# A two-expert-path block on one core: the down projection in halves, POOL and ACT given part of the fused stage's vector work, and 16 shared chunks in the first fused stage

## The chip, the cores and the metric

One core of one Trainium2 chip runs the kernel. The metric is the device time of one execution in microseconds (us), the median of a few runs.

## The reference

The input has 32 sequences of 512 tokens with 256 features, 16,384 tokens in all. Everything is float32.

```
x = x + 0.5 * ffn(layernorm(x))
x = x + attention(layernorm(x))          # 16 heads, window 128
x = x + 0.5 * ffn(layernorm(x))

ffn(x):   shared = (silu(x @ sgw) * (x @ suw)) @ sdw          # 256 -> 512 -> 256, every token
          expert = argmax(x @ gate_w)                         # one of 32
          score  = sigmoid(max(x @ gate_w))
          routed = the expert's own silu-gated FFN on x * score
          return shared + routed
```

## The kernel before

The program runs in stages, one after the other. Each of the two FFNs (tags f1 and f2) has the same chain of stages, and attention (tag at) lies between the two.

1. **The fused stage** (`lead_ffn`, tags f1r and f2r). It normalises and routes all 32 chunks of 512 tokens, and computes the shared FFN of the first `lead` = 8 of them in the same loop. A group is one shared chunk and four routed chunks (`per` = 4). A group has four slots m, one for each 128 columns of the hidden layer. In a slot TensorE (PE) runs the gate and up matmuls (12 of 128x512, L518), then the logits of one chunk (16 small matmuls, L478), then the eight transposes of the next chunk (L468). In slot 0 it also runs the whole down projection of the group before (4 tiles of 128 tokens, 12 matmuls each, L494). Every matmul operand is split in a high and a low part and a product takes three matmuls.
2. **The places** (`places`, f1p and f2p): VectorE (DVE) works out where each token goes in the expert-sorted order.
3. **The shared stage with the scatter** (`shared_ffn`, f1s and f2s): the shared FFN of further chunks (24 in f1, 13 in f2). Beside it GpSimd (POOL) multiplies the normalised rows by the score, eight tiles of 128 rows at a time (`scale_rows`, L878), and sends each tile to its place with an indirect DMA (`send`, L885).
4. **The routed stage** (`routed_ffn`, f1e and f2e): the experts, tile by tile.
5. In f2 alone, a last shared stage (f2t): the remaining `LATE` = 11 chunks, with the routed results gathered back (indirect DMAs on POOL, L891), added on DVE (L968) and written out.

Who does what in the fused stage: DVE multiplies silu by up (`h`, L430), subtracts for the low part (`h_lo`, L432), computes the layernorm statistics (`norm`, L369 to L377), scales the chunk (`scale`, L386), does the arg-max and one-hot (`route`, L394 to L405), makes the low part of the transposed chunk (`low`, L412) and adds the down projection to the residual (`add`, L421). ACT computes silu, casts the high part of h (L348) and evicts the transposes (L336). POOL computes the reciprocal root (L298) and the high part of the transposed chunk (L306). SP issues the plain DMAs. In f1 SP also writes zeros over the expert-sorted buffer, 20 parts of 1 MB: one per group, and the other 12 with a 4 MB tail after the last group (`clear`, L258 and L288).

In the shared stages the down projection of chunk c-1 (`down`, L1034) lies whole in slot 0 of chunk c, and the transposes of chunk c+1 (`turn`, L1022) in slot 2; DVE's low part of them (`lo_of`, L955) follows there. A PSUM bank of the down projection is free again when DVE's `add` (L980) has read it:

```
for j in range(J):
    if positive(J * c + j - 1):
        pe.wait_ge(y_ok, J * c + j - 1)
```

All engines run their programs in order and wait on semaphores; a wait holds up everything behind it on that engine.

Of the kernel before, what the change touches and what calls it, by code (L numbers as in the profile page):

```python
# [20 lines left out]
P = 128  # L21
# [4 lines left out]
LATE = 11  # L26
# [62 lines left out]
def lead_ffn(nc, s, tag, x_d, xn_d, y_d, per, lead, gate_w, shared_w, sw_hi, sw_lo, onehot, top_logit, ident, fill):  # L89
# [3 lines left out]
    with ExitStack() as ctx:  # L93
# [12 lines left out]
        assert per * lead == s.NCH and per in (2, 4) and lead % 2 == 0  # L106
        ORDER = [(-1, 1)] + [(i, k) for i in range(lead) for k in range(per) if (i, k) != (lead - 1, 1)]

        def exists(i, k):
            return 0 <= k < per and (not isinstance(i, int) or (i, k) in ORDER)  # L110

        def seq(i, k):

            return ORDER.index((i, k)) if isinstance(i, int) else 1 + per * i + k

        def side(i, k):

            return seq(i, k) % 2 if isinstance(i, int) else (1 + k) % 2

        def pair(i, k):  # L120

            return seq(i, k) // 2 if isinstance(i, int) else per // 2 * i + (1 + k) // 2

        def away(i, k, n):

            if isinstance(i, int):
                at = ORDER.index((i, k)) + n
                return ORDER[at] if 0 <= at < len(ORDER) else None
            return i + (k + n) // per, (k + n) % per

        def chunk_of(i, k):
            return i + 1 if k == 1 else lead + (per - 1) * i + k - (k > 1)

        def turned_at(i, m):
            return (i, m) if exists(i, m) else None

        def routed_at(i, m):
            at = (i, m - 1) if m else (i - 1, 3)
            return at if exists(*at) else None

        def scaled_at(i, m):
            at = (i, m + 1) if m < 3 else (i + 1, 0)
            return at if exists(*at) else None

        def normed_at(i, m):
            at = (i, m + 2) if m < 2 else (i + 1, m - 2)
            return at if exists(*at) else None

        LG_BANK = {2: {0: 0, 1: 1}, 4: {3: 0, 0: 1, 1: 0, 2: 1}}[per]

        def lg_bank(i, k):
            return 0 if isinstance(i, int) and i == -1 else LG_BANK[k]
# [5 lines left out]
        x = [sb(f"x{u}", [P, J, D]) for u in range(2)]  # L158
# [30 lines left out]
        x_in = [sem(f"x_in{u}") for u in range(2)]  # L189
# [23 lines left out]
        o_ps = sem("o_ps")  # L213
        y_ok = sem("y_ok")
# [9 lines left out]
        def each_group(eng, body):  # L224

            for i in range(4):
                body(i, i % 2, i // 2)
            with eng.Fori(2, lead // 2 - 1) as i:
                for v in range(2):
                    body(2 * i + v, v, i)  # L230
            for v in range(2):
                body(lead - 2 + v, v, lead // 2 - 1)

        with nc.Block() as block:
            @block.sync
            def _(sp):
                def load_x(i, k):
                    sp.dma_start(x[side(i, k)][:], chunk(x_v, chunk_of(i, k))).then_inc(x_in[side(i, k)], 16)
# [4 lines left out]
                def pass_on(i, k):  # L243
# [3 lines left out]
                    ahead = away(i, k, 2)  # L247
# [3 lines left out]
                def store(c, u):  # L251
                    sp.wait_ge(y_ok, J * c + J)
                    sp.dma_start(chunk(y_v, c), y[u][:]).then_inc(y_out[u], 16)

                def clear(i):
                    rows, _, zeros, filled = fill
                    part = rows.rearrange("(g p r) d -> g p r d", g=s.PARTS, p=P)
                    sp.dma_start(part[ds(i, 1)].rearrange("o p r d -> (o p) r d"),  # L258
                                 zeros[:].unsqueeze(1).broadcast_to([P, part.shape[2], D])).then_inc(filled, 16)

                def body(i, v, w):
                    for k in range(per):
                        if exists(i, k):
                            pass_on(i, k)
                        if k == 1:
                            if positive(i):
                                store(i - 1, 1 - v)
                                if exists(i, 1):
                                    load_added(i + 1, 1 - v)
                            if fill:  # L270
                                clear(i)

                load_x(-1, 1)
                load_x(0, 0)
# [3 lines left out]
                pass_on(-1, 1)  # L278
                for u in range(2):
                    load_added(u, u)  # L280
                each_group(sp, body)
                store(lead - 1, 1)
                if fill:
                    for i in range(lead, s.PARTS):
                        clear(i)
                    _, tail, zeros, filled = fill
                    tail = tail.rearrange("(p r) d -> p r d", p=P)
                    sp.dma_start(tail, zeros[:].unsqueeze(1).broadcast_to([P, tail.shape[1], D])).then_inc(filled, 16)  # L288
                for u in range(2):
# [4 lines left out]
            def _(pool):  # L294
                def root(i, k):
                    u = side(i, k)
                    pool.wait_ge(vare_ok, seq(i, k) + 1)
                    pool.tensor_tensor(rstd[u][:], vare[u][:], neg_half[:], ALU.pow).then_inc(rstd_ok, 1)  # L298

                def high(i, c, v):  # L300
# [5 lines left out]
                    pool.tensor_scalar(xT_hi[v][:], xT[side(i, 1)][:], 1.0, 0.0, ALU.mult, ALU.add).then_inc(hi_ok, 1)  # L306

                def body(i, v, w):
                    for m in range(KI):
# [3 lines left out]
                        if at:  # L313
                            root(*at)
# [1964 lines left out]
```

## Time and profile before

| | us |
|---|---|
| median of 3 runs (5031.85 to 5053.57) | 5043.78 |
| the profiled execution | 5041.98 |
| its span in the trace | 5040.4 |

Busy time of the engines in stretches of the profiled execution (the granted clock is a share of full speed):

| stretch, us | what | length | PE | DVE | ACT | POOL | PE clock |
|---|---|---|---|---|---|---|---|
| 61 to 287 | fused stage f1r | 226 | 195 | 174 | 59 | 31 | 0.95 |
| 302 to 380 | zeros, places f1p | 78 | 6 | 42 | 2 | 0.3 | 0.54 |
| 400 to 840 | shared stage f1s | 440 | 419 | 215 | 132 | 180 | 0.99 |
| 3420 to 3680 | fused stage f2r | 260 | 224 | 200 | 67 | 36 | 0.94 |
| 3696 to 3746 | places f2p | 50 | 7 | 44 | 2 | 0.3 | 0.59 |
| 3765 to 4000 | shared stage f2s | 235 | 220 | 117 | 70 | 148 | 0.99 |
| 4000 to 4041 | end of f2s | 41 | 8 | 5 | 1 | 28 | 0.65 |
| 4830 to 5020 | last stage f2t | 190 | 174 | 109 | 54 | 122 | 0.98 |

Matmuls overlap one another in the record, so the time that PE needs for a piece of work is read from the start of one matmul to the start of another, not from the busy time.

### The profile page before, as it was taken

To read this page: it belongs to the slowest core of one execution; us is meant where nothing else is said; L and a number is where in the kernel's file an instruction comes from. 1 tells how busy PE (TensorE), PEld (TensorE's weight loads), DVE (VectorE), ACT (ScalarE), POOL (GpSimd) and SP (SyncE) were. 2 spreads that over 40 slices of the span, in tenths; PEclk is the share of its full clock that TensorE was granted. 3 is DMA by queue.
4 is the path that set the end of the run, shared out by engine and by line. 5 is a ranking of instruction groups with operands and counts; after the bars stand their busy time and mean duration, and the time that the engine had idled before them with its cause. 6 is when DMAs were issued, how large, how long until landed. Compare 5 with 4: busy or idle time off the path is not lost. (4 is left out here: it accounts for less than half of the span.)

```text
span 5040.4 us, 100176 instructions
## 1 busy us (share of the span) xinstructions
PE 4479.6 (89%) x27996; PEld 3593.7 (71%) x27997; DVE 2873.8 (57%) x8507; ACT 1956.7 (39%) x3968; POOL 2270.9 (45%) x2189
## 2 busy tenths in 40 slices
PE   7838997999996899999999999988859779999988
PEld 6737886888885566666666666657747668888877
DVE  7754443333333777777777777767765423333345
ACT  2202232333332455555555555552212223333322
POOL 1104433455554454554554554531116654555355
PEclk9969999999998999999999999998979989999999
DMA  5555444333332555455454554534526433333276
GB/s 188 180 179 171 149 155 133 116 124 121 127 128 71 160 149 150 145 148 150 145 145 144 148 150 139 154 102 149 155 87 200 163 125 125 129 116 128 88 228 221
DMA packets 532109, 729.10 MB, mean 145 GB/s; under 512 B 43633, under 2 KB 391281, under 8 KB 531825
## 3 DMA queue, kind: packets, MB, share of 16 engines
q1 hardware_dynamic: 479600, 558.30, 36.4%
q0 software_dynamic: 52224, 167.82, 10.2%
q8 instruction: 81, 1.33, 0.1%
q14 instruction: 204, 1.66, 0.1%
HBM read 431.29 MB, written 292.55 MB: 144 GB/s over the span
## 5 line engine op out<-in xcount | busy, mean ns | idle before, releaser
L1949 DVE CUSTOM_DVE_ANT_0 at_masked<-at_psS,at_beyond 128x256 f32<-128x256 f32 (+1 forms) x2048 | 909.9, 485 | 328.9 <-PE at_psS L2070 305.4
L1830 ACT ACTIVATE at_probT<-at_psT 128x384 f32<-128x384 f32 x1024 | 453.9, 491 | 267.9 <-PE at_psT L2088 234.9
L2070 PE MATMUL at_psS<-at_k_st,at_q_st 96*128 96x256 f32 (+1 forms) x2048 | 485.9, 320 | 7.3 <-DMA at_q_st<-stack_d 4.4
L1827 ACT ACTIVATE at_probT<-at_psT 128x512 f32<-128x512 f32 x512 | 305.9, 598 | 459.9 <-PE at_psT L2085 459.9
L1757 POOL TENSOR_SCALAR_AFFINE_SELECT at_probT<-at_probT 128x512 f32<-128x512 f32 x384 | 246.3, 641 | 472.1 <-ACT at_probT L1830 370.8
L2070 PEld LDWEIGHTS at_psS<-at_k_st,at_q_st 96*128 96x128 f32 x2048 | 393.0, 196 | 44.8 <-DVE at_nmax L1949 11.3
L2088 PE MATMUL at_psT<-at_q_st,at_k_st 98*128 98x384 f32 x1024 | 392.4, 384 | 30.5 <-ACT at_probT L1830 29.6
L2100 PE MATMUL at_psC<-at_probT,at_v_col 128*32 128x256 f32 (+1 forms) x4096 | 388.6, 451 | 4.5 <-POOL at_probT L1757 0.6
L1761 POOL TENSOR_SCALAR_AFFINE_SELECT at_probT<-at_probT 128x512 f32<-128x512 f32 x384 | 243.9, 635 | 243.4 <-ACT at_probT L1827 243.4
L2088 PEld LDWEIGHTS at_psT<-at_q_st,at_k_st 98*128 98x128 f32 x1024 | 204.4, 200 | 108.1 <-ACT at_probT L1830 97.9
L2085 PE MATMUL at_psT<-at_q_st,at_k_st 98*128 98x512 f32 x512 | 245.7, 481 | 21.2 <-DMA at_q_st<-at_mT_lo 20.2
L1266 DVE TENSOR_TENSOR f2e_h<-f2e_act_g,f2e_psU 128x512 f32<-128x512 f32 x148 | 101.9, 688 | 249.1 <-PE f2e_psU L1314 249.1
L1270 DVE TENSOR_TENSOR f2e_hT_lo<-f2e_psH,f2e_hT_hi 128x512 fp32r<-128x512 f32 x148 | 102.4, 692 | 241.8 <-ACT f2e_hT_hi L1219 241.8
L1266 DVE TENSOR_TENSOR f1e_h<-f1e_act_g,f1e_psU 128x512 f32<-128x512 f32 x144 | 99.1, 688 | 243.0 <-PE f1e_psU L1314 243.0
L2085 PEld LDWEIGHTS at_psT<-at_q_st,at_k_st 98*128 98x128 f32 x512 | 96.9, 190 | 193.8 <-ACT at_probT L1827 153.8
L1270 DVE TENSOR_TENSOR f1e_hT_lo<-f1e_psH,f1e_hT_hi 128x512 fp32r<-128x512 f32 x144 | 99.6, 692 | 237.2 <-ACT f1e_hT_hi L1219 237.2
L1184 POOL TENSOR_TENSOR f1e_w_lo<-f1e_raw,f1e_w_hi 128x3072 fp32r<-128x3072 f32 x32 | 218.2, 6817 | 2.8
L1184 POOL TENSOR_TENSOR f2e_w_lo<-f2e_raw,f2e_w_hi 128x3072 fp32r<-128x3072 f32 x32 | 218.1, 6816 | 2.8
L1182 POOL TENSOR_SCALAR f2e_w_hi<-f2e_raw 128x3072 fp32r<-128x3072 f32 x32 | 88.8, 2774 | 289.4 <-PE f2e_psO L1334 285.3
L1182 POOL TENSOR_SCALAR f1e_w_hi<-f1e_raw 128x3072 fp32r<-128x3072 f32 x32 | 88.8, 2774 | 277.6 <-PE f1e_psO L1334 273.6
L1334 PE MATMUL f2e_psO<-f2e_w_hi,f2e_hT_hi 128*128 x592 | 179.0, 302 | 2.2 <-DVE f2e_hT_lo L1270 2.2
L1334 PE MATMUL f1e_psO<-f1e_w_hi,f1e_hT_hi 128*128 x576 | 174.2, 303 | 1.7 <-DVE f1e_hT_lo L1270 1.7
(427 smaller groups left out, 13736.5 us busy)
## 6 DMA issues: line engine op xcount, KB each, us to landing
stack_d<-at_pr_hi SPq DMA_DIRECT2D x128, 512.0 KB, 2.8
at_k_st<-stack_d SPq DMA_DIRECT2D x128, 384.0 KB, 4.2
at_q_st<-stack_d SPq DMA_DIRECT2D x256, 192.0 KB, 4.9
stack_d<-at_pr_lo SPq DMA_DIRECT2D x128, 256.0 KB, 3.1
grouped_d<-zeros SPq DMA_DIRECT2D x20, 1024.0 KB, 9.8
f2e_x<-grouped_d SPq DMA_DIRECT2D x148, 128.0 KB, 2.1
routed_d<-f2e_o SPq DMA_DIRECT2D x148, 128.0 KB, 1.7
f1e_x<-grouped_d SPq DMA_DIRECT2D x144, 128.0 KB, 2.1
```

The costliest lines, as they stand in the source:

```text
L1184: pool.tensor_tensor(w_lo[:, v * WN:(v + 1) * WN], raw[v][:], hi.bitcast(F32), ALU.subtract).then_inc(split_ok, 1)
L1270: dve.tensor_tensor(hT_lo[u % 2][:], psH[:], hT_hi[u % 2][:].bitcast(F32), ALU.subtract).then_inc(hlo_ok, 1)
L1334: last = pe.matmul(psO[u % 2][:, 0:D], hT[u % 2][:, k * P:(k + 1) * P], w[:, ds(slot * WN + (WD + k * D), D)], start=(g == 0), stop=(g == ...
L1757: pool.affine_select(out=left, in_=left, compare_op=ALU.is_ge, fill=0.0, base=P - WINDOW, pattern=[[0, QUAD], [1, P]], channel_multiplier= ...
L1761: pool.affine_select(out=right, in_=right, compare_op=ALU.is_ge, fill=0.0, base=WINDOW - P, pattern=[[0, QUAD], [-1, P]], channel_multipli ...
L1827: act.activation(probT[t][:, 2 * i:2 * i + 2, 0:2 * P], bank[:].rearrange("p (h q) -> p h q", h=2), ACT.Exp).then_inc(ex_ok, 1)
L1830: act.activation(probT[t][:, i, :], bank[:, 0:3 * P], ACT.Exp).then_inc(ex_ok, 1)
L1949: last = dve.tensor_tensor_reduce(masked[(S_AT[t] + i) % S_BANKS][:, n * 2 * P:n * 2 * P + w].rearrange("p (a c) -> p a c", c=P), psS[(S_A ...
L2070: last = pe.matmul(psS[(S_AT[t] + i) % S_BANKS][:, n * 2 * P:n * 2 * P + w], q_st[g][0:ROWS, head, t * P:(t + 1) * P], k_st[g][0:ROWS, hea ...
L2085: pe.matmul(out[:].rearrange("p (h q) -> p h q", h=2), left, q_st[g][0:ROWS_MAX, 2 * i:2 * i + 2, qs], start=True, stop=True).then_inc(t_p ...
L2088: pe.matmul(out[:, 0:w], left, q_st[g][0:ROWS_MAX, i, qs], start=True, stop=True).then_inc(t_ps, 1)
L2100: last = pe.matmul(psC[i * VW:(i + 1) * VW, FIRST[t] * P:FIRST[t] * P + w], v_col[v][:, t, QUAD * g + i, :], probT[t][:, i, 0:w], start=(t ...
```

## The change

- **Fused stage, down projection.** Its four tiles j are computed two in slot 1 and two in slot 2, where all four were in slot 0. ACT now evicts each tile with a factor 0.5 (`half`), and POOL adds the residual to the whole chunk in one instruction (`add`); DVE's four adds go.
- **Fused stage, other vector work.** POOL now also does `scale` (four 128x256 instructions behind the root) and the low part of the transposed chunk (`halves`, high and low). DVE keeps h, h_lo, norm and route; route moves between h and h_lo, two slots behind the transposes. The transposes come ahead of the logits in a slot, and x has a ring of four buffers.
- **Fused stage, zeros.** One part is cleared in each group; the parts that are left over and the 4 MB tail are issued ahead of the first group.
- **Shared stages.** `down` puts tiles 0 and 1 in slot 0, 2 and 3 in slot 1; the transposes of the next chunk and their high and low parts move from slot 2 to slot 1, ahead of tiles 2 and 3. In f2t the adds of other chunks move from slot 1 to 2.
- **Scatter.** ACT scales the rows, one 128x256 tile at a time, spread over the slots of the first SENDING chunks (14 in f1, 11 in f2); POOL only sends.
- **Shares.** In f1 `lead` goes from 8 to 16 (a group then has two routed chunks) and the shared stage from 24 chunks to 16. In f2 `lead` stays 8, LATE goes from 11 to 12 and the shared stage from 13 to 12.

The diff, cut to its core:

```diff
-LATE = 11
+LATE = 12
...
+        RING = 4
+        PER_GROUP = s.PARTS // lead
+        DOWN_AT = {1: (0, 1), 2: (2, 3)}
+        DOWN_BANK = [0, 1, 1, 0]
...
             @block.sync
+                def body(i):
+                    for m in range(KI):
+                        at = at_slot(i, m + 2)
+                        if at:
+                            pass_on(*at)
+                        if fill:
+                            for n in range(m * PER_GROUP // KI, (m + 1) * PER_GROUP // KI):
+                                clear(PER_GROUP * i[0] + n)
+                    if not first(i):
+                        store(group(i, -1))
...
             @block.gpsimd
+                def scale(i, k):
+                    u, n, un = seq(i, k), side(i, k), side(i, k, RING)
+                    pool.wait_ge(vare_ok, u + 1)
+                    pool.tensor_tensor(rstd[n][:], vare[n][:], neg_half[:], ALU.pow).then_inc(rstd_ok, 1)
+                    pool.wait_ge(rstd_ok, u + 1)
+                    if positive(uses(i, k)):
+                        pool.wait_ge(xn_out[n], 16 * uses(i, k))
+                        pool.wait_ge(t_ok, u - 1)
+                    hold(pool, pool_passed)
+                    for j in range(J):
+                        last = pool.tensor_scalar(xn[n][:, j, :], x[un][:, j, :], mv[n][:, j, 0:1], rstd[n][:, j:j + 1],
+                                                  ALU.subtract, ALU.mult)
+                    last.then_inc(xn_ok, 1)
...
+                    pool.wait_ge(hi_ok, c + 1)
+                    pool.tensor_tensor(xT_lo[v][:], xT[side(i, 1)][:], xT_hi[v][:].bitcast(F32), ALU.subtract).then_inc(lo_ok, 1)
+
+                def add(i):
+                    c, u, w = i
+                    pool.wait_ge(xa_in[u], 16 * w + 16)
+                    pool.wait_ge(half_ok, J * c + J)
+                    pool.tensor_tensor(y[u][:], y[u][:], xa[u][:], ALU.add).then_inc(y_ok, 1)
...
             @block.scalar
+                def half(i, j):
+                    c, u, w = i
+                    act.wait_ge(o_ps, J * c + j + 1)
+                    if j == 0 and positive(w):
+                        act.wait_ge(y_out[u], 16 * w)
+                    act.mul(y[u][:, j, :], psO[DOWN_BANK[j]][:, 0:D], 0.5).then_inc(half_ok, 1)
...
             (shared stages)
+        DOWN_AT = {0: (0, 1), 1: (2, 3)}
+        SENDING = min(count - 1, 14)
...
+                def scale_row(t):
+                    u, i = t // GT % 2, t // GT // 2
+                    if t % GT == 0:
+                        act.wait_ge(source_in[u], 16 * i + 16)
+                        if i:
+                            act.wait_ge(sent[u], 16 * GT * i)
+                    act.mul(scaled[u][:, t % GT, :], source[u][:, t % GT, :], scatter[1][:, t:t + 1]).then_inc(scaled_ok, 1)
...
-                        if m == KI - 2 and not is_last(c):
+                        if m == 1 and not is_last(c):
                             hi_of(c + 1, 1 - u)
+                        if scatter:
+                            for t in rows_at(KI * c + m):
+                                scale_row(t)
...
-        lead = s.NCH // 4
+        lead = s.NCH // 2 if out_d is None else s.NCH // 4
```

## Rows read from the trace of the kernel before

**Rows 1.** By tile, gate matmuls of four stages; count: ns min/median/max, first to last start.
```profile
L518 PE MATMUL f1r_psG<-f1r_xT_hi,f_sw_hi x64: 392/476/797, 21.3 to 280.6; 128*128 128x512 f32 x64
...
L1049 PE MATMUL f1s_psG<-f1s_xT_hi,f_sw_hi x192: 389/395/794, 390.9 to 841.1; 128*128 128x512 f32 x192
...
L1049 PE MATMUL f2s_psG<-f2s_xT_hi,f_sw_hi x104: 389/395/794, 3753.9 to 3998.7; 128*128 128x512 f32 x104
...
L1049 PE MATMUL f2t_psG<-f2t_xT_hi,f_sw_hi x88: 389/395/793, 4812.7 to 5021.5; 128*128 128x512 f32 x88
```

**Rows 2.** Timeline of PE, one group of the fused stage; start, length in us.
```profile
120.03 0.39 PE L494 MATMUL f1r_psO<-f_sw_hi,f1r_h_hi 128*128 128x256 f32 x1 [1.42 <-DVE f1r_h_lo L432]
...
121.45 0.28 PE L494 MATMUL f1r_psO<-f_sw_hi,f1r_h_lo 128*128 128x256 f32 x1
...
145.03 0.48 PE L518 MATMUL f1r_psG<-f1r_xT_hi,f_sw_hi 128*128 128x512 f32 x1
...
147.92 1.87 PE L478 MATMUL f1r_psO<-f1r_gw,f1r_xT 128*128 128x32 f32 x16
149.62 1.07 PE L468 MATMUL f1r_psT<-ident,f1r_xn 128*128 128x128 f32 x8
150.45 0.48 PE L518 MATMUL f1r_psG<-f1r_xT_hi,f_sw_hi 128*128 128x512 f32 x1
...
154.91 0.39 PE L494 MATMUL f1r_psO<-f_sw_hi,f1r_h_hi 128*128 128x256 f32 x1 [1.40 <-DVE f1r_h_lo L432]
```

**Rows 3.** Timeline of DVE in slot 1 of the same group.
```profile
137.34 0.69 DVE L430 TENSOR_TENSOR f1r_h<-f1r_act_g,f1r_psU 128x512 f32<-128x512 f32 x1
...
139.32 1.38 DVE L386 TENSOR_SCALAR f1r_xn<-f1r_x,f1r_mv,f1r_rstd 128x256 f32<-128x256 f32 x4
140.61 0.28 DVE L394 TENSOR_REDUCE f1r_mx<-f1r_psO 128x4 f32<-128x128 f32 x1
...
142.11 1.40 DVE L369 BATCH_NORM_STATS2 f1r_stats<-f1r_x 128x6 f32<-128x256 f32 x4
...
144.17 0.69 DVE L430 TENSOR_TENSOR f1r_h<-f1r_act_g,f1r_psU 128x512 f32<-128x512 f32 x1
```

**Rows 4.** Waits of PE, f1r from 25 to 287 us, then f2t: total, times, longest.
```profile
PE f1r_psO L494 <- DVE f1r_y L421: 23.8, 7, 3.9
...
PE f2t_psG L1049 <- DVE f2t_xT_lo L955: 18.3, 11, 2.5
```

**Rows 5.** Timeline around the end of the fused stage, in f1 and in f2.
```profile
300.33 30.97 SPq L258 DMA_DIRECT2D grouped_d<-zeros  x12
...
335.57 1.28 ACT L633 ACT_TABLE_LOAD   x1 [47.68 <-PEq L80]
...
3694.39 0.38 SPq L253 DMA_DIRECT2D y_d<-f2r_y  x1
3698.47 1.28 ACT L633 ACT_TABLE_LOAD   x1 [17.70 <-PEq L80]
```

**Rows 6.** Timeline at the end of f2s: DVE's last add, POOL's last send, f2e's first load.
```profile
4011.54 0.42 DVE L980 SCALAR_TENSOR_TENSOR f2s_y<-f2s_psO,f2s_x 128x256 f32<-128x256 f32 x1 [1.01 <-PE f2s_psO L1034]
...
4036.05 0.96 POOL L885 DMA_INDIRECT grouped_d<-f2s_scaled,place  x1 [0.30 <-issue]
4040.86 1.78 SPq L1141 DMA_DIRECT2D f2e_x<-grouped_d  x4
```

**Rows 7.** Groups by line, whole program: count, busy us, mean ns, idle before.
```profile
L1184 POOL TENSOR_TENSOR f1e_w_lo<-f1e_raw,f1e_w_hi 128x3072 fp32r<-128x3072 f32 x32 | 218.2, 6817 | 2.8
...
L1182 POOL TENSOR_SCALAR f1e_w_hi<-f1e_raw 128x3072 fp32r<-128x3072 f32 x32 | 88.8, 2774 | 277.6 <-PE f1e_psO L1334 273.6 <-DMA f1e_raw<-in_routed_down_w 4.0
...
L1225 ACT ACTIVATE f1e_o<-f1e_psO 128x256 f32<-128x256 f32 x144 | 55.3, 384 | 165.8 <-PE f1e_psO L1334 165.8
```

**Rows 8.** Timeline in f1s: a POOL multiply and a DVE subtraction that meet.
```profile
426.11 3.60 POOL L878 TENSOR_TENSOR f1s_scaled<-f1s_source,f_score 128x2048 f32<-128x2048 f32 x1 [15.48 <-DMA f1s_source<-xn_d]
...
427.91 2.36 DVE L992 TENSOR_TENSOR f1s_h_lo<-f1s_h,f1s_h_hi 128x512 fp32r<-128x512 f32 x1 [0.69 <-ACT f1s_h_hi L943]
```

More of the change, by code:

```diff
@@ new lines, in at_slot, with later @@
+        def at_slot(i, n):
+            at = group(i, n // KI), n % KI
+            return at if exists(*at) else None
+        def later(i, k, n):
+            ahead = seq(i, k) + n
+            if not isinstance(ahead, int):
+                g = 1 + per * i[1] + k + n - 1
+                return (i[0] - i[1] + g // per, g // per % 2, i[2] + g // per // 2), g % per
+            if ahead >= s.NCH:
+                return None
+            if ahead == 0:
+                return START, 1
+            g, m = (ahead - 1) // per, (ahead - 1) % per
+            if g == LAST and m >= 1:
+                m += 1
+            return (g, g % 2, g // 2), m
@@ L256, in clear @@
+                def clear(n):
                     rows, _, zeros, filled = fill
                     part = rows.rearrange("(g p r) d -> g p r d", g=s.PARTS, p=P)
-                    sp.dma_start(part[ds(i, 1)].rearrange("o p r d -> (o p) r d"),
+                    sp.dma_start(part[ds(n, 1)].rearrange("o p r d -> (o p) r d"),
                                  zeros[:].unsqueeze(1).broadcast_to([P, part.shape[2], D])).then_inc(filled, 16)
[L261 to L271, printed above, removed]
@@ L275, in _ @@
+                load_x(START, 1)
+                for n in range(1, 3):
+                    load_x(*later(START, 1, n))
                 sp.dma_start(gw[:], gate_w.rearrange("(k p) e -> p k e", p=P)).then_inc(gw_in, 16)
@@ new lines, in down @@
+                    bank_free(bank)
+                    js = slice(j * P, (j + 1) * P)
+                    g = 0
+                    for k in range(KI):
+                        for t, w in ((h_hi, sw_hi), (h_hi, sw_lo), (h_lo, sw_hi)):
+                            last = pe.matmul(psO[bank][:, 0:D], t[u][:, k, js], w[2][:, k, :], start=(g == 0),
+                                             stop=(g == 3 * KI - 1))
+                            g += 1
+                    last.then_inc(o_ps, 1)
@@ new lines, in down, with body @@
+                    former[bank] = (half_ok, J * c + j + 1)
+                def body(i):
+                    c, v, _ = i
+                    if not first(i):
+                        back = group(i, -1)
+                        for bank, k in ((0, 2), (1, 1)) if per == 4 else ((0, 0), (1, 1)):
+                            former[bank] = (lg_ok, seq(back, k) + 1)
+                        if per == 2:
+                            former[0] = (half_ok, J * (c - 2) + J) if positive(c - 1) else former[0]
+                    pe.wait_ge(lo_ok, c + 1)
```

402 lines of the change are left out of this document (182 added, 220 removed).

## Prediction

> **What bounds the kernel now.** I read the stages first, since the change touches the fused and shared stages only; the routed stages, attention and the places stay as they are. The gate matmuls by tile give the length of each stage [rows 1]. The timelines of PE and DVE in one group then show what sets the pace, and the waits of PE confirm it.
>
> In the fused stage PE's own work in a slot is 147.92 - 145.03 = 2.89 us of gate and up, 1.70 of logits and 0.83 of transposes, together 5.42 [rows 2]. A quarter of the down projection has its twelfth matmul 1.42 us after its first, so about 1.45 a quarter and 5.8 for all four. A group of four routed chunks needs 4 x 5.42 + 5.8 = 27.5 us of PE. It takes 154.91 - 120.03 = 34.9. The missing 7.4 us is DVE: its slot takes 144.17 - 137.34 = 6.83 us, of which 1.98 is h, the wait for ACT's cast and h_lo, 1.29 the scaling, 1.50 the route and 2.06 the statistics [rows 3]. Four such slots fill 27.3 us before the four adds and `low`. PE sees it as the wait for DVE's add ahead of the third tile, 23.8 us in seven groups [rows 4].
>
> In the shared stages a chunk needs 4 x 2.89 + 5.8 + 0.83 = 18.2 us of PE. The last gate matmul of a stage starts three slots, about 15.3 us, into its last chunk, so the chunk period is (841.1 - 390.9 - 15.3) / 23 = 18.9 us in f1s, (244.8 - 15.3) / 12 = 19.1 in f2s and (208.8 - 15.3) / 10 = 19.35 in f2t [rows 1]. These stages are PE-bound to within 4 to 6%. In f2t the loss is PE's wait for the low part of the next chunk, 18.3 us in eleven chunks [rows 4].
>
> Two stretches have PE idle altogether. In f1 SP issues twelve clears after the last group, 31.0 us, and the places start 35.2 us after their first; in f2, without clears, they start 4.1 us after the store [rows 5]. At the end of f2s, DVE's last add ends at 4012.0 but POOL's last send starts at 4036.05 and the next stage loads at 4040.86 [rows 6].
>
> **The change part by part.** The sum is made against the profiled execution, 5041.98 us, 1.6 us more than its span and 1.8 below the median.
>
> *Pace of a group.* DVE loses the scaling, the adds and `low`. What stays is 1.98 + 1.50 + 2.06 = 5.54 us a slot, some of the route now inside the wait for ACT's cast: 22 us for four routed chunks, 15 for two (routes and statistics only twice), under PE's 27.5 and 4 x 2.89 + 5.8 + 2 x 2.53 = 22.4. POOL gains per routed chunk four 128x256 scalings. The trace has no such instruction; one-input work runs at 2774 / 3072 = 0.90 ns a column and two-input work at 2.22 [rows 7], which bounds one between 0.23 and 0.57 us; I take 0.4, as its arithmetic has one tensor input and a fixed part comes on top, so 1.6 a chunk. The low part and the add are two-input, 1024 columns: 2.3 each. POOL's added work is 7.8 us in a group of two and 11 in a group of four, under PE's time. ACT gains four quarter evictions, 4 x 0.384 [rows 7], 1.5 us in an engine that is under a third busy. So PE sets the pace. I add 0.3 us for the fourth tile, whose bank waits until DVE, after h of slot 2, has compared the logits of the chunk before, and 0.3 for the rest. With two routed chunks slot 3 is only 2.89 us long, and POOL's chain there (add, then statistics from DVE, then root and scaling) ends about when PE reaches the transposes of slot 1; it could cost up to one 2.3 us instruction a group. I take 23.0 for two and 28.2 for four.
>
> *First fused stage.* Now, from the first gate matmul at 21.3 to the last store at 300 it takes 279 us. After: a first group without a down projection, 16.6; 14 groups of 23.0, 322; a last group with one routed chunk, 20; and an end of 12 (the wait for h_lo, four tiles, ACT's halves and POOL's add): 371. That is +92.
>
> *Second fused stage.* The same code before, so also 279 us. After: 21.7 + 6 x 28.2 + 25.6 + 13 = 229, or -50.
>
> *Zeros.* The 31 us between store and places goes. Four clears and the tail, 8 MB, move ahead of the first group, where SP's queue also carries the loads and stores of the first chunks. The ring of four has seven chunks loaded or asked for before them, so little waits behind: bounds 0 and +15, I take +2. Behind these issues in SP's queue stand the passes of chunk 3 on, which POOL's scaling needs two chunks later. Sum -29.
>
> *Shared stage of f1.* Eight chunks less at 18.9 is -151. For the other 16, the halves give DVE the time of two gate-up slots to free a bank, and POOL's multiplies, which hold up h_lo (below), go. I take 18.4 for 18.9: -8. Bounds: 18.2, and 18.9 as now. Together -159. The row scaling on ACT is nine tiles a chunk, 9 x 0.384 = 3.5 us.
>
> *Shared stage of f2.* From 3753.9 to 4040.86 it takes 287 us. The sends alone are 128 x (0.96 + 0.30) = 161 us [rows 6], less than 11 chunks at 18.4, so POOL no longer ends last. After: 12 x 18.4, the same 9.8 us from the thirteenth chunk's period to the last add, and the 4.1 us between stages: 235. That is -52. New waits: ACT's first row of every eight waits for the source load and for the sends two groups back, and behind it on ACT stands the next silu. PE asks for the h of a slot two slots later, so some 4 us of such a wait are covered.
>
> *Last stage.* One chunk more. The transposes move a slot ahead, which removes the 1.7 us wait a chunk. But slots 2 and 3 are now both bare gate-up, and DVE's adds of other chunks move to slot 2, so h_lo of slot 3 comes about 1 us after PE wants it for the down projection. I take 19.2: 12 x 19.2 - 11 x 19.35 = +17. Bounds +8 (18.4) and +21 (19.5).
>
> Sum: 92 - 50 - 29 - 159 - 52 + 17 = -181, so 4861.
>
> **A port that POOL and DVE share.** In f1s the subtraction h_lo, 0.69 us elsewhere, took 2.36 when it started inside a POOL multiply; it ended 0.56 us after the multiply did [rows 8]. So it waited for all of the multiply. In the shared stages the change takes that collision away. In the fused stage it brings new ones: POOL's two 2.3 us instructions in each group, and the scalings, against h_lo and the route's two-SBUF-operand steps. If DVE has slack, this stays hidden, as I assume; if one 2.3 us hold reaches PE in each of the 22 inner groups, the time is 4861 + 51 = 4912.
> The Trainium skill states it as a rule (SBUF — State Buffer, "Who interferes with whom"): DVE and GpSimd share a port pair, a DVE instruction with two SBUF inputs contends with a GpSimd one that reads SBUF, and whichever comes second is blocked for the whole of the other. The trace agrees with its 2.36 us. By the rule every such meeting costs up to a whole POOL instruction, which speaks against giving POOL elementwise work: 4912 against 4861.
>
> **The rivals.**
> 1. *The port and POOL's chain set the fused group's pace.* For it: the meeting in [rows 8] and the tight end of slot 3. Against: DVE's 15 us in a group of 22.4. Time 4912; with both POOL instructions of each group in full, 4963. Chance 0.21.
> 2. *ACT's waits reach PE in the scatter.* SP issues a source load only behind the store of the chunk before, so loads can land late. If 14 loads in each stage stop PE for 3.5 us, +98: 4959. Against: the two slots of cover. Chance 0.07.
> 3. *Slower: the group's period is a chain that does not shrink with fewer routed chunks.* From transposes over ACT's eviction, POOL's two halves (1.0 + 2.3) to the next group's gate matmul. If both fused stages keep 34.9 us a group, f1r costs 14 x 11.9 = 167 more and f2r's 50 is not gained: 5078. With f2r unchanged it turns into a loss once a group of two takes (181 - 50) / 14 = 9.4 us more than 23.0, at 32.4. For it: PE does wait for DVE at the same place in each group now. Against: I count some 7 us of slack in that chain. Chance 0.04.
> 4. *The doubling of groups buys nothing*: f1r's extra 92 us is paid, and the shared stages shrink, but the rest (f2r, f2s, the pace) stays: 92 - 151 - 29 + 19 = -69, or 4973. Chance 0.06.
>
> **How the numbers follow.** The forecast has 0.62. Its own bounds: PE's bare 22.4, 27.5 and 18.2 us, +8 in f2t and no cost at the start give 8 + 4 + 6 + 9 + 2 = 29 less, 4832; one POOL instruction a group (51), the present periods in the shared stages (8 + 8), +4 and +13 give 4945. These bounds may miss one time in six, so they hold 0.52; with rival 1 up to both POOL instructions in full (4963) and rival 2 (4959) a range of 4832 to 4963 holds 0.80. 0.5% of the time, 25 us, is about what a measurement can tell. Faster by more than that: 0.94, all but rival 3 and a few accidents; within it 0.02; slower 0.04.
>
> **What would show it.** Right: gate starts in f1r 23 us apart from group to group and in f2r 28; places in f1 starting about 4 us after the store; f2e loading some 4 us after the last add of f2s; no subtraction above 1 us in the shared stages. Wrong: PE waits for xn, xT_lo or h_lo in the fused stages of over 1 us a group; silu waiting for DMA in f1s or f2s; a period over 19.5 in f2t.

## The result and the profile after

The changed kernel takes 4966.07 us (median of four runs, 4959.28 to 4971.89) against 5041.42 for the kernel before (median of four runs too), a ratio of 0.9849 [0.9823, 0.9874]. The forecast was 4861, with a range of 4832 to 4963. The change is faster by 1.5%, not by the 3.6% forecast, and the time lies 3 us above the range, less than its runs differ by; the forecast itself is missed by 105 us. The profiled execution took 4964.18 us, with a span of 4962.4.

First, by tile, the gate matmuls of the kernel after (count: ns min/median/max, first to last start), which answer [rows 1]:

```profile
L558 PE MATMUL f1r_psG<-f1r_xT_hi,f_sw_hi x128: 392/400/776, 27.2 to 480.6; 128*128 128x512 f32 x128
...
L1096 PE MATMUL f1s_psG<-f1s_xT_hi,f_sw_hi x128: 387/392/795, 555.7 to 831.7; 128*128 128x512 f32 x128
...
L558 PE MATMUL f2r_psG<-f2r_xT_hi,f_sw_hi x64: 392/477/774, 3421.7 to 3653.0; 128*128 128x512 f32 x64
...
L1096 PE MATMUL f2s_psG<-f2s_xT_hi,f_sw_hi x96: 389/391/794, 3729.1 to 3938.3; 128*128 128x512 f32 x96
...
L1096 PE MATMUL f2t_psG<-f2t_xT_hi,f_sw_hi x96: 387/389/795, 4727.9 to 4943.2; 128*128 128x512 f32 x96
```

The two places where PE stood idle, in the timeline after (start, length in us): the last store of f1r and the first step of the places in f1, then DVE's last add of f2s and the next stage's first load. They answer [rows 5, 6].

```profile
494.81 0.37 SPq L281 DMA_DIRECT2D y_d<-f1r_y  x1
498.90 1.28 ACT L669 ACT_TABLE_LOAD   x1 [6.60 <-PEq L80]
...
3948.80 0.42 DVE L1028 SCALAR_TENSOR_TENSOR f2s_y<-f2s_psO,f2s_x 128x256 f32<-128x256 f32 x1 [1.01 <-PE f2s_psO L1081]
...
3953.18 0.83 SPq L1190 DMA_DIRECT2D f2e_x<-grouped_d  x2
```

From such rows follows the length of each stage in us. The forecast is the row of before and the prediction's term. The last column is a version from the experiments below (add-and-multiply scaling, POOL's add last).

| Stretch | before | forecast | after | best version |
|---|---|---|---|---|
| start to f1r's first gate matmul | 21.3 | 21.3 | 27.2 | 22.3 |
| f1r, to its last store | 278.6 | 371 + 2 | 467.6 | 369.6 |
| store to places | 35.7 | 4.1 | 4.1 | 4.0 |
| f1s, to f1e's first load | 465.1 | 306 | 290.9 | 291.3 |
| f2r's first load to its first gate matmul | 19.0 | 19.0 | 24.6 | 19.7 |
| f2r, to its last store | 281.7 | 232 | 247.6 | 231.3 |
| f2s, to f2e's first load | 287.0 | 235 | 224.1 | 224.2 |
| f2t, to the end | 227.7 | 245 | 234.5 | 234.5 |

The miss is one stage. f1r became 189 us longer, where 94 were forecast; the two starts lost 5.9 and 5.6 us, and f2r gained 34 for 50. Every other changed stretch came out as forecast or better. The unchanged code from f1e's first load to f2r's first load took 2537.7 us before and 2550.5 after; over the kernels of this study it ran from 2531.2 to 2551.3, so 13 us there are no more than this code varies by from kernel to kernel; why it varies is open.

The waits of PE after (total us, times, longest) say whom f1r waits for; they answer [rows 4]:

```profile
PE f1r_psT L511 <- POOL f1r_xn L338: 74.1, 29, 15.2
...
PE f2r_psT L511 <- POOL f2r_xn L338: 28.0, 8, 17.4
...
PE f2t_psO L1081 <- DVE f2t_h_lo L1040: 12.2, 9, 3.7
```

DVE's add is gone from the list. PE now waits twice in almost every group for POOL's scaling (behind the 15.2 us at the start, 58.9 us in 28 times), the prediction's own sign of being wrong. POOL's timeline over one group shows why:

```profile
160.70 1.03 POOL L331 TENSOR_TENSOR f1r_rstd<-f1r_vare,f1r_neg_half 128x4 f32<-128x4 f32 x1 [7.74 <-DVE f1r_vare L444]
162.05 5.49 POOL L338 TENSOR_SCALAR f1r_xn<-f1r_x,f1r_mv,f1r_rstd 128x256 f32<-128x256 f32 x4 [0.32 <-POOL f1r_rstd L331]
167.51 2.37 POOL L356 TENSOR_TENSOR f1r_y<-f1r_y,f1r_xa 128x1024 f32<-128x1024 f32 x1
170.00 1.03 POOL L331 TENSOR_TENSOR f1r_rstd<-f1r_vare,f1r_neg_half 128x4 f32<-128x4 f32 x1
171.39 5.71 POOL L338 TENSOR_SCALAR f1r_xn<-f1r_x,f1r_mv,f1r_rstd 128x256 f32<-128x256 f32 x4 [0.37 <-POOL f1r_rstd L331]
179.79 1.05 POOL L348 TENSOR_SCALAR f1r_xT_hi<-f1r_xT 128x1024 fp32r<-128x1024 f32 x1 [2.69 <-ACT f1r_xT L389]
...
189.55 1.03 POOL L331 TENSOR_TENSOR f1r_rstd<-f1r_vare,f1r_neg_half 128x4 f32<-128x4 f32 x1 [6.26 <-DVE f1r_vare L444]
```

DVE's timeline over the same group, at the two ends of the loop:

```profile
160.45 0.17 DVE L444 TENSOR_SCALAR f1r_vare<-f1r_mv 128x4 f32<-128x4 f32 x1
...
168.44 1.47 DVE L444 TENSOR_SCALAR f1r_vare<-f1r_mv 128x4 f32<-128x4 f32 x1
...
184.50 0.69 DVE L471 TENSOR_TENSOR f1r_h<-f1r_act_g,f1r_psU 128x512 f32<-128x512 f32 x1 [9.69 <-PE f1r_psU L558]
...
189.30 0.17 DVE L444 TENSOR_SCALAR f1r_vare<-f1r_mv 128x4 f32<-128x4 f32 x1
```

Four scalings take 5.5 to 5.7 us where 1.6 were forecast. The second vare, 0.17 us alone, starts inside POOL's add and ends with it. Statistics done at 160.62 pass through root, scaling, add, root and scaling to 177.1: 16.5 us. Then PE turns the chunk, runs logits, gate and up to DVE's h at 184.50; route, h_lo and the next statistics end at 189.47: 12.4 us. Together 28.9 us a group, against 22.4 of PE's work; the other groups start 28.2 to 30.5 us apart. PE's own part of the loop is longer by its clock, too: six of the 128x512 matmuls behind the transposes start 0.43 us apart here, and 0.23 in the next slot. POOL itself is busy for only 19.1 of them (these rows and xT_lo's 2.38), so no count of POOL's busy time shows the bound: it is a loop over three engines (DVE, POOL, PE), in which each waits for another.

### The profile page after: what moved, and what is told of

It is laid out like the page before. It is cut to its first block and busy times, and to the rows that moved or that the text cites. A ratio compares the mean times of both kernels' runs of the same rounds, so it can differ in the third digit from the quotient of the medians.

```text
span 4962.4 us, 100678 instructions
## 1 busy us (share of the span) xinstructions
PE 4473.3 (90%) x27930; PEld 3591.8 (72%) x27933; DVE 2703.8 (54%) x8123; ACT 2089.4 (42%) x4304; POOL 2614.8 (53%) x2469
## 5 line engine op out<-in xcount | busy, mean ns | idle before, releaser
L2134 PE MATMUL at_psT<-at_q_st,at_k_st 98*128 98x512 f32 x512 | 246.5, 482 | 20.2 <-DMA at_q_st<-at_mT_lo 19.1
L921 POOL DMA_INDIRECT grouped_d<-f1s_scaled,place x128 | 126.5, 988 | 178.5 <-ACT f1s_scaled L973 152.8
L921 POOL DMA_INDIRECT grouped_d<-f2s_scaled,place x128 | 129.3, 1010 | 129.9 <-ACT f2s_scaled L973 95.1
```

Of the source, the lines that this page charges most:

```text
L921: pool.indirect_dma_start(out=scatter[0], out_offset=bass.IndirectOffsetOnAxis(ap=place[:, t:t + 1], axis=0), in_=scaled[u][:, t % GT, :], ...
L2134: pe.matmul(out[:].rearrange("p (h q) -> p h q", h=2), left, q_st[g][0:ROWS_MAX, 2 * i:2 * i + 2, qs], start=True, stop=True).then_inc(t_p ...
```

## The experiments

The theory (T1) was that POOL's scaling is dear and is a link of this loop. Its rivals: POOL's other instructions, or the port, hold the group; or fewer routed chunks in a group buy something by themselves.

**Scaling back on DVE**, one slot ahead of its use; POOL keeps the root.

```diff
             (gpsimd)
-                    for j in range(J):
-                        last = pool.tensor_scalar(xn[n][:, j, :], x[un][:, j, :], mv[n][:, j, 0:1], rstd[n][:, j:j + 1],
-                                                  ALU.subtract, ALU.mult)
...
             (vector)
+                    for j in range(J):
+                        last = dve.tensor_scalar(xn[n][:, j, :], x[un][:, j, :], mv[n][:, j, 0:1], rstd[n][:, j:j + 1],
+                                                 ALU.subtract, ALU.mult)
...
+                        at = at_slot(i, m + 1)
+                        if at:
+                            scale(*at)
```

> The scaling goes back to DVE, one slot ahead of its use; POOL keeps the root, the low part, the add. Theory (POOL's scaling with two per-partition scalars, 1.22 us a tile, is a link of the loop from statistics to the next transposes and paces the groups of two): the f1r group falls from 28.9 us to 22-23.5, the two fused stages lose some 80 and 15 us, their starts about 5 each, so 4855 (4840 to 4880). Rival (POOL's two-operand steps, or the port that it shares with DVE, hold the group): f1r keeps 27 us or more a group and the time stays above 4920.

4858.21 us, 0.9631 [0.9615, 0.9647]. f1r takes 394.3 us, its groups start 24.1 to 24.5 us apart, f2r takes 244.6, only 3 us less. T1 holds for f1r. That the time is the forecast's 4861 within 3 us is luck: f1r is 21 us and f2r 13 us above their forecasts, and the three shared stages 36 us below. The same instruction by tile on DVE, 0.41 us for POOL's 1.22:

```profile
L444 DVE TENSOR_SCALAR f1r_xn<-f1r_x,f1r_mv,f1r_rstd x128: 400/406/2518, 9.9 to 385.2; 128x256 f32<-128x256 f32 x128
```

**Constants in place of the per-partition scalars.**

```diff
-                        last = pool.tensor_scalar(xn[n][:, j, :], x[un][:, j, :], mv[n][:, j, 0:1], rstd[n][:, j:j + 1],
+                        last = pool.tensor_scalar(xn[n][:, j, :], x[un][:, j, :], 0.0, 1.0,
                                                   ALU.subtract, ALU.mult)
```

> POOL's scaling stays where it is but takes the constants 0.0 and 1.0 in place of the per-partition mean and rstd, so the fused stages leave the normalisation out (xn is x). Theory (the per-partition scalars make the instruction dear): one takes about 0.4 us, the f1r group 23.5 us or less, time 4850 (4835 to 4880). Rival (POOL's scaling is dear because of its size or its SBUF access, whatever the scalars): 1.2 us each, time 4964 as the changed kernel.

4890.04 us, 0.9696 [0.968, 0.9712], between the two. By tile:

```profile
L338 POOL TENSOR_SCALAR f1r_xn<-f1r_x x128: 1063/1071/1952, 10.2 to 405.4; 128x256 f32<-128x256 f32 x128
```

This version leaves the normalisation out, as said. My reason for the price was wrong: the two scalars cost 0.15 us of 1.22. Yet 0.6 us less a chunk took 57 us off f1r (410.4). So the loop's price per link is not its length alone, and what makes the scaling dear was open.

**POOL's add behind the scaling in slot 3.**

```diff
-                        if m == 3 and not first(i):
-                            add(group(i, -1))
                         at = at_slot(i, m + 2)
                         if at:
                             scale(*at)
+                        if m == 3 and not first(i):
+                            add(group(i, -1))
```

> POOL's add of the finished chunk is put behind the scaling in slot 3, so one 2.4 us instruction leaves the stretch between statistics and transposes. Theory (that stretch is a loop that paces the group): the f1r group falls from 28.9 by about 2.4 us to 26.5, 14 times, so 4964 - 35 = 4930. Rival (the pace is set by the sum of POOL's work or by something that is not on this loop): no change, 4964 within 10.

4936.77 us, 0.9781 [0.9763, 0.9799]. f1r falls from 467.6 to 429.4, so 2.7 us a group, near the add's 2.4, as the loop says; f2r grows by 8.3 to 255.9. No work was removed, only its place in POOL's order changed.

**Eight shared chunks in the first fused stage.**

```diff
-        lead = s.NCH // 2 if out_d is None else s.NCH // 4
+        lead = s.NCH // 4
```

> The first fused stage takes 8 shared chunks with four routed ones in each group, as before the change; the rest of the change stays. Theory (groups of four are bound by PE, so POOL's dear scaling is hidden there): f1r gate to store about 248 us as in f2r, f1s 8 chunks longer at 17.4, so 4964 - 220 + 139 = 4883. Rival (16 groups of two pay by themselves, and the slow scaling is only a small loss): slower than 4964.

4885.75 us, 0.9686 [0.967, 0.9702]. f1r takes 261.8 us and f1s, with 24 chunks, 431.7. In groups of four, which PE's work fills to 27.5 us, the dear scaling costs little (30.5 to 30.9 a group, but for one that starts 41.9 us behind the one before).

**The two together: scaling on DVE and eight shared chunks** (both diffs above).

> The scaling on DVE (as in the run with that alone) and the first fused stage with 8 shared chunks. Theory (with the scaling off the loop both kinds of group are bound by PE, and moving eight chunks between the stages moves PE's work, not its amount): within 15 of the run with 16, so 4858 +- 15. Rival (fewer routed chunks in each group pay by themselves, since DVE gets slack): 4858 + 20 or more.

4866.22 us, 0.9666 [0.9645, 0.9687], 8 us from the run with 16, whose interval touches this one. So no gain from the doubling is seen. But the comparison is not a clean one. In all four runs with eight shared chunks, one group near the start of f1r begins 40.3 to 42.3 us behind the one before, where the later ones are 28.7 to 30.9 apart; f1r takes 10 to 20 us more than f2r, which has the same groups and no clears (here 257.7 and 247.7). In the last of these runs (the last version below with eight shared chunks) POOL's scaling waits 14.9 us there for the store of an earlier xn, whose issue stands behind the 4 MB clear in SP's queue, and PE waits 14.3 us for the scaling. No run with 16 shared chunks has such a wait. So a single late group, and not the pace of the groups, can make up the 8 us.

**A price list of POOL instructions**, added behind the last add of f1r on the changed kernel.

> The changed kernel, and behind POOL's last addition in the first fused stage a row of POOL instructions that nothing uses: the tensor-scalar on 128x256 four times in each of nine forms (constants or per-partition scalars, one operation or two, subtract first or multiply first), on 128x1024 in two, and a two-operand subtraction with a broadcast mean. Theory S (the order subtract-then-multiply makes it dear): with multiply first and add behind, 0.4 us on 128x256, subtract first 1.07. Theory O (a fixed part of an instruction on POOL): all forms on 128x256 take 1 us or more, whatever the operations. Theory P (each per-partition scalar costs 0.07 us): 1.07 with constants, 1.22 with two.

By tile, in the order: constants with subtract-multiply, multiply-add, multiply-subtract, add-multiply, multiply alone; scalars with subtract alone, multiply alone, multiply-add, multiply-subtract; then 128x1024 with subtract-multiply, multiply-add, and a two-operand subtraction:

```profile
L384 POOL TENSOR_SCALAR f1r_probe<-f1r_x x4: 1077/1079/1079, 499.6 to 502.7; 128x256 f32<-128x256 f32 x4
L389 POOL TENSOR_SCALAR f1r_probe<-f1r_x x4: 407/408/408, 503.8 to 505.0; 128x256 f32<-128x256 f32 x4
L394 POOL TENSOR_SCALAR f1r_probe<-f1r_x x4: 1070/1072/1081, 505.4 to 508.6; 128x256 f32<-128x256 f32 x4
L399 POOL TENSOR_SCALAR f1r_probe<-f1r_x x4: 407/407/408, 509.7 to 510.8; 128x256 f32<-128x256 f32 x4
L404 POOL TENSOR_SCALAR f1r_probe<-f1r_x x4: 849/850/857, 511.3 to 513.8; 128x256 f32<-128x256 f32 x4
L409 POOL TENSOR_SCALAR f1r_probe<-f1r_x,f1r_mv x4: 925/926/928, 514.7 to 517.4; 128x256 f32<-128x256 f32 x4
L414 POOL TENSOR_SCALAR f1r_probe<-f1r_x,f1r_rstd x4: 926/928/930, 518.4 to 521.1; 128x256 f32<-128x256 f32 x4
L419 POOL TENSOR_SCALAR f1r_probe<-f1r_x,f1r_rstd,f1r_mv x4: 552/558/563, 522.2 to 523.8; 128x256 f32<-128x256 f32 x4
L424 POOL TENSOR_SCALAR f1r_probe<-f1r_x,f1r_rstd,f1r_mv x4: 1222/1222/1227, 524.5 to 528.1; 128x256 f32<-128x256 f32 x4
L428 POOL TENSOR_SCALAR f1r_probe<-f1r_x x1: 3641/3641/3641, 529.4 to 529.4; 128x1024 f32<-128x1024 f32 x1
L432 POOL TENSOR_SCALAR f1r_probe<-f1r_x x1: 1047/1047/1047, 533.1 to 533.1; 128x1024 f32<-128x1024 f32 x1
L436 POOL TENSOR_TENSOR f1r_probe<-f1r_x,f1r_mv x1: 1896/1896/1896, 534.2 to 534.2; 128x1024 f32<-128x1024 f32 x1
```

It is the pair of operations. Multiply and add, in either order, take 0.41 us with constants and 0.56 with two scalars; every form with a subtraction, and even one operation alone, takes 0.85 to 1.22. Four times the columns cost 3.4 times as much with a subtraction and 2.6 times with multiply and add, so the difference is a price per column, not a fixed part. No theory had all of it: it is not the order (multiply-subtract is dear too); the two scalars add 0.15 us, as theory P said, but to either pair, so they are not what makes the scaling dear.

**Add the negated mean, then multiply**, still on POOL.

```diff
+                    dve.tensor_scalar(nmean[u][:], mv[u][:, :, 0], -1.0, None, ALU.mult)
...
-                        last = pool.tensor_scalar(xn[n][:, j, :], x[un][:, j, :], mv[n][:, j, 0:1], rstd[n][:, j:j + 1],
-                                                  ALU.subtract, ALU.mult)
+                        last = pool.tensor_scalar(xn[n][:, j, :], x[un][:, j, :], nmean[n][:, j:j + 1], rstd[n][:, j:j + 1],
+                                                  ALU.add, ALU.mult)
```

> POOL's scaling stays on POOL and keeps its two per-partition scalars, but adds the negated mean (one small DVE instruction more a chunk) and multiplies, instead of subtracting and multiplying. Theory (the operation pair sets the price: 0.558 us measured for two scalars with multiply and add, 1.222 with a subtraction): 0.56 us each, 2.2 a chunk for 4.9, the loop shortens by 2.6 us a turn and PE's clock stays at its upper level, f1r group at 24 to 24.5 as with the scaling on DVE, f2r group at 28, total 4850 (4835 to 4870). Rival (a loop through POOL holds the group whatever the price of the scaling): 4890 or more, as with constants and subtraction.

4889.35 us, 0.9692 [0.967, 0.9715]: a miss of 39 us, although the scaling took its 0.56 us and f2r came to 233.5. It is the time that the rival gave. f1r took 422.3, with groups 23.8 to 28.5 us apart. The timelines of POOL and DVE in one group show what took the place of the dear scaling:

```profile
194.96 2.40 POOL L357 TENSOR_TENSOR f1r_y<-f1r_y,f1r_xa 128x1024 f32<-128x1024 f32 x1
...
195.33 2.18 DVE L457 TENSOR_TENSOR f1r_cand<-f1r_at_top,f1r_from_e 128x128 f32<-128x128 f32 x1
...
198.78 1.40 DVE L435 BATCH_NORM_STATS2 f1r_stats<-f1r_x 128x6 f32<-128x256 f32 x4
...
201.09 1.02 POOL L332 TENSOR_TENSOR f1r_rstd<-f1r_vare,f1r_neg_half 128x4 f32<-128x4 f32 x1 [3.74 <-DVE f1r_vare L446]
```

cand takes 0.29 us alone. Started inside POOL's add it ends 0.15 us after the add: it waited out all of it, as in [rows 8]. Between 60 and 380 us, 24 cands take 28.9 us, so one of the two in each group meets the add. And cand stands ahead of the statistics in DVE's order, so its 1.9 us are in the loop; the add itself is not, since POOL, done with it, then waits 3.74 us for DVE's vare. The scaling had become short enough for the add to fall onto the route. The Trainium skill (SBUF — State Buffer, "Who interferes with whom") states of the shared port that a DVE instruction with two SBUF inputs contends with a GpSimd one that reads SBUF, and the trace agrees in this pair.

The meeting alone does not make up the miss. From 60 to 400 us PE waits 22.4 us in 13 times for the scaling, at most 1.9; with the scaling on DVE it was 21.4 us in 14, at most 1.6. What differs is PE's granted clock, 0.90 from 60 to 380 us against 1.00 there. Two groups of this run, each with the same matmuls and a meeting (windows: busy us of PE, PEld, DVE, ACT and POOL, the granted clock, DMA share, GB/s):

```profile
118.80:142.90 24.10, 22.71 (x145) 20.11 (x144) 13.88 (x40) 8.15 (x16) 12.40 (x13) 1.00 0.55 175
193.80:223.20 29.40, 27.47 (x145) 24.26 (x144) 13.97 (x40) 8.15 (x16) 12.69 (x14) 0.83 0.44 143
```

So the 28 us by which f1r is longer than with the scaling on DVE are for the most part PE at the lower of its two levels. Why it fell to that level here and not there, with waits so alike, no run shows.

**The same, with eight shared chunks.**

> The same add-and-multiply scaling with 8 shared chunks in the first fused stage. Theory (groups of four at PE's pace, 28, against 24.4 for two and 17.4 for a shared chunk): 16 groups of two cost 394 + 291, 8 of four some 240 + 430, so 4850 - 15 = 4835. Rival (both kinds of group bound by PE, only the work moved): 4850 +- 10.

4852.02 us, 0.9631 [0.961, 0.9651], 37 us faster than with 16, where 15 were expected: groups of four feel the collision less (29.1 a group). The time is 17 us above the theory's 4835 and inside the rival's range, but the groups are near the theory's pace; f1r has the one late group (40.3 us) and takes 252.2, where f2r takes 233.8.

**Add and multiply, and POOL's add last** (both diffs above).

> Add-and-multiply scaling on POOL, and POOL's add of the finished chunk behind the scaling in slot 3. Theory (with the cheap scaling what holds the group of two at 24.6 to 28.5 is the port: DVE's step cand takes 2.19 us for 0.29 when it falls into POOL's add, and it stands ahead of the statistics in the loop): cand back at 0.3 us, f1r group 24 to 24.5, total 4850 to 4862. Rival (the loop itself is too long without it): groups still 26 or more, 4880 to 4890.

4826.84 us, 0.959 [0.957, 0.9609], the fastest here; by the two ratios 2.6% below the changed kernel, and 23 us below the least that was expected. The groups start 22.2 to 22.8 us apart, where 24 to 24.5 were expected. 25 cands between 60 and 340 us take 7.3 us. POOL's timeline in one group, with the add in the gap ahead of the next chunk's halves, and the DVE step that the add now meets:

```profile
184.83 2.67 POOL L339 TENSOR_SCALAR f1r_xn<-f1r_x,f1r_nmean,f1r_rstd 128x256 f32<-128x256 f32 x4 [0.37 <-POOL f1r_rstd L332]
187.47 2.36 POOL L357 TENSOR_TENSOR f1r_y<-f1r_y,f1r_xa 128x1024 f32<-128x1024 f32 x1
187.69 2.69 DVE L478 TENSOR_TENSOR f1r_h_lo<-f1r_h,f1r_h_hi 128x512 fp32r<-128x512 f32 x1 [0.69 <-ACT f1r_h_hi L410]
190.20 1.09 POOL L349 TENSOR_SCALAR f1r_xT_hi<-f1r_xT 128x1024 fp32r<-128x1024 f32 x1 [0.37 <-ACT f1r_xT L390]
```

The meeting has not gone: it has moved from a step that the statistics stand behind to the h_lo of slot 3, behind which DVE idles for 2.96 us, and PE waits for no engine from 60 to 380 us.

The windows from 64 to 176 us show what a loop costs beside its length. First the kernel after:

```profile
64.00:176.00 112.00, 96.90 (x554) 83.84 (x553) 52.97 (x152) 31.97 (x62) 74.90 (x52) 0.92 0.46 145
```

and this version:

```profile
64.00:176.00 112.00, 111.86 (x717) 99.65 (x716) 69.56 (x200) 40.68 (x80) 62.59 (x65) 1.00 0.61 193
```

PE fills 111.86 of 112 us at clock 1.00. After the change it idled 15.1 us of 112 and was granted 0.92 on the mean, so for part of the time the lower of its two levels; and PE's own part of the loop (turn, logits, gate and up) is then longer. That fits the run with constants, in which shortening a link brought more than the link. An estimate of the clock's part from the traces: of the 768 gate and up matmuls of f1r, 132 take over 0.6 us after the change and 6 in this version; those start 0.43 us apart and the others 0.23, so some 20 to 25 us of the 98 by which f1r differs are the clock in these matmuls alone.

**The same, with eight shared chunks.**

> The same with 8 shared chunks in the first fused stage. In groups of four a collision of that kind also takes 2 us in one chunk or two (29.1 a group against 28.1 in the run with constants). Theory (the port's hold is on the way to the next group there too): 28.1 to 28.5 a group, 13 times 0.8 less than 4852, 4840. Rival (PE or DVE holds groups of four): 4852 +- 5.

4845.56 us, 0.9629 [0.961, 0.9648], between the theory and its rival; groups of four at 28.7. With both kinds of group at PE's pace, 16 groups of two are 19 us better. But this is the run with the wait named above: one group starts 40.3 us behind the one before, and f1r takes 251.4 us where f2r with the same groups takes 231.4. The waits from 20 to 110 us (total, times, longest):

```profile
POOL f1r_xn L339 <- DMA xn_d<-f1r_xn: 16.6, 2, 14.9
...
PE f1r_psT L513 <- POOL f1r_xn L339: 14.3, 1, 14.3
```

Two groups of 22.7 us are 45.4, one of 28.7 and a shared chunk of 17.6 are 46.3. So it is not shown that the doubling buys anything beyond sparing that one wait.

**Row scaling back on POOL in the shared stages**, as multiplies of 128x2048; the halves stay.

```diff
-                            for t in rows_at(KI * c + m):
-                                scale_row(t)
...
+                    pool.tensor_tensor(scaled[u][:], source[u][:],
+                                       scatter[1][:, g * GT:(g + 1) * GT].unsqueeze(2).broadcast_to([P, GT, D]),
+                                       ALU.mult).then_inc(scaled_ok, 1)
```

> The changed kernel with the row scaling of the scatter back on POOL, as multiplies of 128x2048 (3.6 us each, 16 a stage); the halves of the down projection stay. Theory L (DVE's wait for these multiplies made the old period of 18.9 in f1s): f1s goes back toward 18.9 a chunk, up to +24 us. Theory H (the halves made it 17.4): f1s stays within 6 us of 291. Both: in f2s POOL's 58 us of multiplies come on top of 161 to 200 of sends, so it ends last again, f2s +20 to +60. Total 5000 to 5045 under L, 4985 to 5025 under H.

5005.26 us, 0.9926 [0.99, 0.9952]. f1s stays at 290.8 although h_lo meets the multiplies again (longest 3.18 us, by tile below); f2s grows from 224.1 to 271.2, as POOL's sends end last (timeline: DVE's last add, then one of the last sends):

```profile
L1049 DVE TENSOR_TENSOR f1s_h_lo<-f1s_h,f1s_h_hi x64: 691/693/3175, 566.1 to 838.3; 128x512 fp32r<-128x512 f32 x64
...
3970.44 0.42 DVE L1037 SCALAR_TENSOR_TENSOR f2s_y<-f2s_psO,f2s_x 128x256 f32<-128x256 f32 x1 [1.01 <-PE f2s_psO L1090]
...
3993.32 0.96 POOL L930 DMA_INDIRECT grouped_d<-f2s_scaled,place  x1 [0.30 <-issue]
```

So the scaling on ACT is worth 47 us in f2s and, with the other edits in place, nothing in f1s. The 47 us are not the port's: the collisions were there in f1s and cost nothing.

**The down projection of the shared stages in one piece.**

```diff
-        DOWN_AT = {0: (0, 1), 1: (2, 3)}
+        DOWN_AT = {0: (0, 1, 2, 3)}
```

> The changed kernel with the four quarters of the shared stages' down projection back in one piece behind slot 0; all else stays, the earlier transposes and the row scaling on ACT too. Theory (the halves, not the end of the collisions with POOL, brought f1s from 18.9 to 17.4 a chunk): f1s +24, f2s +18, f2t +10 to +18, total 5010 to 5025. Rival (it was the earlier transposes and low part): f1s and f2s within 6 us of the changed kernel, total 4966 +- 10.

4983.0 us, 0.9882 [0.9861, 0.9904]: +4.6 us in f1s, +8.1 in f2s, +6.7 in f2t. The halves are worth 19 us, a third of what I expected. Taken back one at a time, neither they nor the row scaling explain most of f1s' gain per chunk. The two were not taken back together, so each may hide what the other costs, and the transposes and the low part a slot earlier were not tried alone. The cause of f1s' gain stays open.

## Why the prediction was wrong

- **The step that failed** is the price of POOL's scaling, "I take 0.4", with bounds 0.23 and 0.57. It measured 1.22 with its subtraction. The row under the 0.4 [rows 7] was a one-input instruction, a multiply and an add with constants (`w_hi`, L1182), whose column price I took for every tensor-scalar. For that pair the estimate was good (0.41 with constants, 0.56 with scalars): the step took size and operand count for the price and left out the operations. The bounds held neither operations nor scalars, so the range did not either. The Trainium skill (GPSIMD Engine Reference, "Engine selection") calls one-input elementwise work on this engine roughly line-rate; the runs agree for multiply-add, 0.41 us against 0.41 for DVE's scaling, and disagree for subtract-multiply, 1.08.
- **What hung on it**: that POOL's chain in slot 3 "ends about when PE reaches the transposes of slot 1; it could cost up to one 2.3 us instruction a group." With 1.22 it cost some 7 us a group (98 us of f1r over 14 groups, against the best version), part of it by PE's clock. The way was a chain, as in rival 3, but not the one that rival 3 named (transposes, ACT's eviction, POOL's halves), and not the port of rival 1. PE's clock was no term of the prediction. Rivals 1 (up to 4963), 2 (4959) and 4 (4973) gave times near 4966, none by what happened. Rival 1's port was mostly hidden in f1r behind the dear scaling and appeared in the run with the cheap one.
- **The pace of a group**, 23.0 and 28.2, is what the best version shows (22.2 to 22.8, and 28.7). Its f1r takes 369.6 us and its f2r 231.3, against 371 and 229 forecast (232 by the row of before, 281.7, which the prediction took for 279). So the count of PE's work was right, and DVE stays below it (69.56 us busy of 112).
- **Zeros**, -29: right (35.7 to 4.1, and 1.0 us later in the start of the best version). The start of the changed kernel lost 5.9 by the same scalings. With eight shared chunks, where a late group follows the same early clears, f1r is 10 to 20 us longer than f2r; the bound was 15.
- **Shared stage of f1**, -159 for 174 measured, and **of f2**, -52 for 63: mis-sized downwards. PE's floor of 18.2 a chunk is not one: from the second chunk on, the gate matmuls of f1s start 17.6 us apart from chunk to chunk after, and 19.1 before. The prediction's formula gives 17.4 and 18.9, as it leaves out that the first chunk has no down projection ahead of it. PE idled 20.7 of 450 us in f1s before and none of 276 after. Before, its waits in f1s were 12.1 us for h_lo, 8.7 for the low part of the next chunk and 4.6 for DVE's add; after, 2.2, 2.5 and none. One reason given, that DVE's collisions with POOL's multiplies go, brings nothing once the other edits are in; what it brought without them was not tried. The sends in f2s were right.
- **Last stage**, +17 for 6.8: the direction and the wait for h_lo (12.2 us) are as forecast, the chunk is about 0.9 us cheaper.
- **Rival 2** did not happen: ACT's rows took 0.50 us each for 0.384, and it waited 20.3 us for sources in f2s, but no wait of PE there names ACT, and those for DVE come to 7.8 us. **Rival 4**, doubling buys nothing, holds within 8 us with DVE scaling; with the loop short 16 shared chunks are 19 us better, but about as much is the one wait of f1r with eight, so this rival is not refuted.

## What to carry to other kernels

Price a moved instruction by a row with the same engine, the same operations and the same kinds of operands, not by its columns; where there is none, set the upper bound by the dearest row of that engine per column. When work leaves a bound engine for an idle one, draw the loop through all engines and add its latencies: the idle engine can pace a group while it is busy for 19 of 29 us. Then look at what else the shortened loop makes meet: order on the new engine (its add before or after the scaling) was worth 62 us, 53 of them in f1r, with the same instructions.

## What the hardware showed

- POOL's tensor-scalar on 128x256 with one operation (0.85 us) takes twice as long as with two, multiply and add (0.41). No form with a subtraction was below 0.92.
- The same step, subtract and multiply with two scalars, takes 0.41 us on DVE and 1.22 on POOL, a factor of three.
- PE's granted clock was 0.92 on the mean with waits in each group (15.1 us idle in 112) and 1.00 without. The idle time alone does not decide it: in the same window the run with the scaling on DVE had 7.7 us idle at 1.00, and the cheap scaling on POOL 6.2 us at 0.95. Where the clock falls, the loop lengthens by more than the wait: two like groups of the latter run took 24.1 us at 1.00 and 29.4 at 0.83.
